# The causal mask moves from a TensorE matmul into VectorE's search for the maxima, and two normalisations move to GpSimd

### Which function is being tuned?

```python
x = x + layernorm(attn(layernorm(x)))
x = x + layernorm(ffn(layernorm(x)))          # router, top-2 of 8 experts, gelu, gated sum

def attn(x):
    q, k, v = ...                              # einsum with Wq, Wk, Wv, per head
    scores = einsum('bhse,bhte->bhst', q, k)
    scores = where(causal, scores / sqrt(E), -inf)
    out = einsum('bhst,bhte->bhse', softmax(scores), v)
    y = x + heads(out) @ Wo
    return (y - mean(y)) * rsqrt(var(y) + 1e-3) * gamma + beta
```

### What does the change do?

The mask becomes an f32 tile of 256 columns, zeros and then the triangle. PE no longer adds it with two matmuls per pair. VectorE adds it in four instructions per pair, one per head and block, each of which writes the negated masked scores back to PSUM and gives the minimum of them; the exponential takes them with a scale of -1. The semaphore for the maxima is split by head. For all batches but the last, the two normalisations of the layer tail (before gamma and beta, and after) are done by GpSimd.

```diff
-        mask = sb("mask", [P, 2, P], BF16)
+        mask = sb("mask", [P, S])
...
-        mx = sem("mx")
+        mx = [sem(f"mx{k}") for k in range(2)]
...
                 for k, r in heads:
-                    mm(SC[par][:, k, EARLY_Q], qk[r, 0, 0:P], qk[r, 1, 0:P], start=False, stop=False,
-                       skip_group_check=True)
-                for k, r in heads:
-                    last = mm(SC[par][:, k, P:S + P], ident_bf[:], mask[:].rearrange("p n t -> p (n t)"),
-                              start=False, stop=True, skip_group_check=True)
+                    last = mm(SC[par][:, k, EARLY_Q], qk[r, 0, 0:P], qk[r, 1, 0:P], start=False, stop=True,
+                              skip_group_check=True)
                 last.then_inc(s_mm, 1)
...
             def maxima(p, par):
                 dve.wait_ge(s_mm, p + 1)
-                v.tensor_reduce(nmax[:, par, 2:4], SC[par][:, :, EARLY_Q], AX_X, ALU.max, negate=True)
-                v.tensor_reduce(nmax[:, par, 0:2], SC[par][:, :, LATE_Q], AX_X, ALU.max, negate=True).then_inc(mx, 1)
+                for k in range(2):
+                    for n, (cols, m) in enumerate(((EARLY_Q, mask[:, P:S]), (LATE_Q, mask[:]))):
+                        at_q = 2 * (1 - n) + k
+                        last = v.tensor_tensor_reduce(SC[par][:, k, cols], SC[par][:, k, cols], m, -1.0, -MASKED,
+                                                      ALU.add, ALU.min, nmax[:, par, at_q:at_q + 1])
+                    last.then_inc(mx[k], 1)
...
-                        if j == 6:
-                            finish(b - 1)
...
-                        if j == 3:
-                            first_norm(b - 1)
...
             def exps(p, par, k):
-                act.wait_ge(mx, p + 1)
+                act.wait_ge(mx[k], p + 1)
                 a.activation(prob[:, par, k, 0:P], SC[par][:, k, EARLY_Q], ACT.Exp,
-                             bias=nmax[:, par, 2 + k:3 + k], accum_out=den[:, par, 2 + k:3 + k])
+                             scale=-1.0, bias=nmax[:, par, 2 + k:3 + k], accum_out=den[:, par, 2 + k:3 + k])
...
+            def normalise(kind, dst, src):                     # GpSimd
+                for t in range(T):
+                    last = q.tensor_scalar(dst[:, t, :], src[:, t, :], mv[kind][:, t, 0:1], rstd[kind][:, t:t + 1],
+                                           ALU.subtract, ALU.mult)
+                return last
...
                 inverse_root("a", T, att_eps, b + 1)
                 if not is_last(b):
+                    pool.wait_ge(sem("rstd_a"), b + 1)
+                    normalise("a", z1, att).then_inc(sem("z1_done"), 1)
...
                 inverse_root("z", T, ln_eps, b + 1)
                 if not is_last(b):
+                    pool.wait_ge(sem("rstd_z"), b + 1)
+                    normalise("z", z3, z2).then_inc(sem("z3_done"), 1)
```

More of the change, by code:

```diff
@@ L83, in sandwich_kernel @@
         ident = sb("ident", [P, P])
-        ident_bf = sb("ident_bf", [P, P], BF16)
-        mask = sb("mask", [P, 2, P], BF16)
+        mask = sb("mask", [P, S])
         half = sb("half", [P, GT])
@@ L435, in _ @@
             qk_proj(0)
-            pe.wait_ge(sem("mask_ok"), 1)
             pe.wait_ge(qk_sb, 1)
@@ L723, in _ @@
             v.tensor_tensor(wv_lo[:], wv_in[:], wv_hi[:].bitcast(F32), ALU.subtract).then_inc(sem("wv_ok"), 1)
+            dve.wait_ge(sem("mask_ok"), 1)
             maxima(0, 0)
@@ L760, in batch @@
                         if j == 2:
-                            first_norm(b - 1)
+                            last_first_norm()
                         if j == 3:
@@ L764, in batch @@
                         if j == 5:
-                            finish(b - 1)
+                            last_finish()
                     if there(b) and there(b, -1):
@@ L881, in attention_stats, with last_first_norm @@
                 layer_stats("a", att, T, b + 1)
[L883 to L890, removed]
+            def last_first_norm():
+                dve.wait_ge(sem("rstd_a"), B)
+                normalise("a", z1, att, T)
+                dve.drain()
+                v.tensor_tensor(z2[:], z1[:], gamma_t[:], ALU.mult)
+                dve.drain()
+                v.tensor_tensor(z2[:], z2[:], beta_t[:], ALU.add).then_inc(sem("z2_done"), 1)
             def second_stats(b):
@@ L894, in second_stats, with last_finish @@
                 layer_stats("z", z2, T, b + 1)
[L896 to L902, removed]
+            def last_finish():
+                dve.wait_ge(sem("rstd_z"), B)
+                normalise("z", z3, z2, T)
+                dve.drain()
+                dve.wait_ge(sem("x_res_ld"), 16 * B)
+                v.tensor_tensor(x1[:, at(B - 1, T, T), :], x_res[:], z3[:], ALU.add).then_inc(sem("x1_done"), 1)
             dve.wait_ge(sem("consts_ok"), 1)
@@ L1066, in exps @@
             def exps(p, par, k):
-                act.wait_ge(mx, p + 1)
+                act.wait_ge(mx[k], p + 1)
                 a.activation(prob[:, par, k, 0:P], SC[par][:, k, EARLY_Q], ACT.Exp,
-                             bias=nmax[:, par, 2 + k:3 + k], accum_out=den[:, par, 2 + k:3 + k])
+                             scale=-1.0, bias=nmax[:, par, 2 + k:3 + k], accum_out=den[:, par, 2 + k:3 + k])
                 a.activation(prob[:, par, k, P:3 * P], SC[par][:, k, LATE_Q], ACT.Exp,
-                             bias=nmax[:, par, k:k + 1], accum_out=den[:, par, k:k + 1]).then_inc(exp_done[k], 1)
+                             scale=-1.0, bias=nmax[:, par, k:k + 1], accum_out=den[:, par, k:k + 1])\
+                    .then_inc(exp_done[k], 1)
             def pT0_copy(p):
@@ L1206, in _ @@
             pool.wait_ge(sem("ident_ok"), 1)
-            q.tensor_copy(ident_bf[:], ident[:])
-            q.affine_select(out=mask[:], in_=mask[:], compare_op=ALU.is_ge, fill=MASKED, base=0,
-                            pattern=[[0, 2], [-1, P]], channel_multiplier=1).then_inc(sem("mask_ok"), 1)
+            q.affine_select(out=mask[:, P:S], in_=mask[:, P:S], compare_op=ALU.is_ge, fill=MASKED, base=0,
+                            pattern=[[-1, P]], channel_multiplier=1).then_inc(sem("mask_ok"), 1)
             def inverse_root(kind, tiles, eps, n):
```

### What did one profiled run look like?

One profiled execution on the slowest core, in us unless ns is written; L12 is line 12 of the kernel. 1 busy time (PEld: TensorE's weight loads), 2 busy tenths in 40 slices (PEclk: granted clock), 3 DMA queues, 4 the chain that ended last, 5 costly groups with the idle time before them and its releaser, 6 DMA issues.

```text
span 811.4 us, 19170 instructions
## 1 busy us (share of the span) xinstructions
PE 748.5 (92%) x5936; PEld 614.8 (76%) x5937; DVE 621.2 (77%) x2357; ACT 528.7 (65%) x1739; POOL 266.9 (33%) x397
## 2 busy tenths in 40 slices
PE   4899999999999999999999999999878789999965
PEld 3787777887878788787878878787767678888941
DVE  3678898988888898888888888888967565555526
ACT  4677777877777777877777787877645434444415
POOL 3005334133231313323131332313125544344425
PEclk9999999999999999999999999999989999999978
DMA  8230000000000000000000000000011222222146
GB/s 199 91 89 8 8 8 22 14 22 18 12 21 8 22 14 22 18 11 22 8 21 15 21 15 14 22 1 22 5 41 57 61 76 60 60 59 59 56 143 188
DMA packets 51623, 33.14 MB, mean 41 GB/s; under 512 B 10960, under 2 KB 48336, under 8 KB 51536
## 3 DMA queue, kind: packets, MB, share of 16 engines
q1 hardware_dynamic: 46608, 22.73, 10.7%
q0 software_dynamic: 4352, 9.05, 3.1%
q10 hardware_dynamic: 576, 0.27, 0.1%
HBM read 19.81 MB, written 12.22 MB: 39 GB/s over the span
## 4 chain that ended last, share of the span: by engine, by line
PE 77%; ACT 8%; DVE 6%; issue 3%; another core or an unknown queue 2%; DMA 1%; DVEq 1%; ACTq 0%; POOL 0%; POOLq 0%; SPq 0%
PE PT1O L411 11%; PE SC L397 9%; PE A L417 6%; PE M L376 5%; PE M L378 5%; PE M L377 5%; PE SC L403 4%; PE PT L581 4%; PE A L592 4%; PE SC L592 3%; PE PT L424 3%; PE SC L400 3%; PE PT L425 3%; PE PT1O L428 3%; PE SC L376 2%
## 5 line engine op out<-in xcount | busy, mean ns | idle before, releaser
L1064 ACT ACTIVATE qk<-M 128x512 f32<-128x512 f32 x128 | 76.7, 599 | 129.3 <-PE M L378 129.3
L1070 ACT ACTIVATE prob<-SC,nmax 128x256 f32<-128x256 f32 x256 | 126.0, 492 | 0.0
L411 PE MATMUL PT1O<-pT,v_sb 128*64 128x256 f32 (+1 forms) x1024 | 112.7, 340 | 13.2 <-issue 8.1
L411 PEld LDWEIGHTS PT1O<-pT,v_sb 128*64 128x64 f32 x1024 | 66.1, 137 | 56.2 <-issue 23.5
L702 DVE TENSOR_SCALAR prob<-prob,rden 128x256 f32<-128x256 f32 x256 | 101.6, 397 | 9.1
L1277 POOL DMA_INDIRECT expert_rows<-v_sb,got x72 | 69.6, 966 | 90.0 <-ACT v_sb L1153 85.1
L1068 ACT ACTIVATE prob<-SC,nmax 128x128 f32<-128x128 f32 x256 | 97.0, 379 | 0.0
L397 PE MATMUL SC<-qk 64*128 64x256 f32 x512 | 91.5, 435 | 0.8 <-ACT qk L1064 0.8
L1008 DVE COPY hidT<-PT 128x512 f32<-128x512 f32 x72 | 49.8, 691 | 53.8 <-PE PT L581 45.6
L1270 POOL DMA_INDIRECT sent_rows<-rec,slot x64 | 63.7, 996 | 72.6 <-DVE slot L858 54.5
L696 DVE TENSOR_REDUCE nmax<-SC 128x2 f32<-128x512 f32 x128 | 87.2, 681 | 0.0
(11 more groups left out here) (182 smaller groups left out, 1862.2 us busy)
## 6 DMA issues: line engine op xcount, KB each, us to landing
got<-sent_rows SPq DMA_DIRECT2D x72, 66.0 KB
w_in<-expert_rows SPq DMA_DIRECT2D x16, 256.0 KB, 3.7
x_in<-L_attn_x SPq DMA_DIRECT2D x16, 128.0 KB, 2.1
w_in<-L_ffn_w SPq DMA_DIRECT2D x1, 2048.0 KB, 12.3
x_res<-L_attn_x SPq DMA_DIRECT2D x16, 128.0 KB, 2.1
w_sb<-L_ffn_w SPq DMA_DIRECT2D x8, 256.0 KB, 4.4
out<-y_out SPq DMA_DIRECT2D x8, 256.0 KB, 2.3
expert_rows<-v_sb,got POOLq DMA_INDIRECT x72
```

The source lines that it names most:

```text
L411: last = mm(O[k * E:(k + 1) * E, cols], v_sb[:, t, h * E:(h + 1) * E], src[:, k, :], start=(t == 0), stop=(t == 1), skip_group_check=True)
L1064: a.activation(qk[:], M[:].rearrange("p (i s) -> p i s", i=2), ACT.Copy).then_inc(qk_sb, 1)
L1070: a.activation(prob[:, par, k, P:3 * P], SC[par][:, k, LATE_Q], ACT.Exp, bias=nmax[:, par, k:k + 1], accum_out=den[:, par, k:k + 1]).then_ ...
```

### How fast was the old version?

| | before |
|---|---|
| time, median of 3 runs | 810.33 us (810.08 to 811.54) |
| profiled execution, its own time | 813.21 us |
| its span in the profile | 811.4 us |
| PE busy | 748.5 us, 92% |
| VectorE (DVE) busy | 621.2 us, 77% |
| ScalarE (ACT) busy | 528.7 us, 65% |
| GpSimd (POOL) busy | 266.9 us, 33% |

### What happened to the run time?

Run time went up by 2.3%.

| | before | after |
|---|---|---|
| time, median of 8 runs each | 810.49 us (809.18 to 812.91) | 829.17 us (827.83 to 831.43) |
| ratio to before, 95% interval | | 1.0228 (1.0212 to 1.0243) |
| span of the profiled execution | 811.4 us | 827.9 us |

The account below looks back on a forecast made before the run. VectorE was to bound the kernel: a net 0.35 to 0.55 us more work makes a pair about 4.5 us, 0.06 us more, times 128 some 8 us. Forecast 818 us, range 798 to 838.

Parts of the forecast that it names:

- VectorE would set the pace: In attention, VectorE at 4.5 us per pair paces the kernel, since PE's product with the values waits for its copy.
- The masking operations would cost 0.5 to 0.7 us more per pair: Attention maxima on VectorE: four masking operations with accumulator reads replace two reductions, 0.5 to 0.7 us more per pair.
- VectorE's gaps would fit into 4.5 us: VectorE in attention: 4.2 to 4.4 us busy per pair, 4.5 us with gaps between dependent small operations.
- PE would give back 19 us if it alone set the pace: Two mask matmuls per pair leave PE, a 0.15 us slot: about 19 us over 128 pairs, up to 27 us.
- The other way that the forecast named: Accumulator reads cost nothing, gaps close, PE keeps pace at 4.3 us a pair: about 795 us; chance of faster 0.32.
- The four normalisations on GpSimd would give VectorE 0.17 us per pair back: Layer tail: four normalisations of 0.342 us per eight pairs leave VectorE for GpSimd, giving back 0.17 us per pair.

### Why the direction was right and the size wrong

The forecast was 8 us slower, in a range that held the measured time; the kernel became 18.7 us slower (ratio 1.0228, interval 1.0212 to 1.0243). Two causes were shown. The larger is the mask on VectorE: 12.2 us of the loss with that part alone. The other is that GpSimd's layer-norm work now runs beside a VectorE operation and stretches it: 10 us of the loss went when that operation was moved. Without that collision GpSimd's help saves about 3.5 us, so that 12.2 - 3.5 + 10 is the whole loss.

*VectorE would set the pace.* This held, but not because VectorE was full: in the changed kernel it was idle for 11.6% of a window of attention. What counts is that PE's product with the values waits for a copy that VectorE makes behind the maxima. With the mask alone on VectorE, and the normalisations where they had been, the kernel took 822.55 us against 810.39 us: 12.2 us of the 18.7. PE gives back some 10 us for its two matmuls (801.42 us against 811.32 us with the mask left out), and VectorE takes some 23 us. That it is mostly VectorE's time was shown by an operation without use in the masking's place: without any mask, one 200-column reduction more per pair, 0.26 us, brought 16 to 17 of these 23 us back (817.49 us), and 1.07 of the 1.17 us per batch in batches 2 to 14. The rest, some 6 us, was not taken apart. With the mask alone on VectorE, PE's busy share in a window of attention fell from 98.2% to 94.4%.

*The masking operations would cost 0.5 to 0.7 us more per pair.* Too much. From the first start to the next instruction the maxima took 0.94 us before and 1.23 us after, so 0.29 us more. The forecast added durations, whose ends overlap the next start, and 0.05 to 0.1 us for each accumulator read; the reads last 141 ns, but the next operation starts as they start.

*VectorE's gaps would fit into 4.5 us.* Here the sum contradicts its own reading. VectorE's free 0.58 us per pair were taken for gaps that mostly stay, but 4.2 to 4.4 us of work came to 4.5 us "with its gaps", which leaves 0.1 to 0.3 us; with the 0.41 us that were no listed wait it would have been 4.6 to 4.8 us. In batches 2 to 14 a pair went from 35.70/8 = 4.46 us to 37.12/8 = 4.64 us, 0.18 us more where the forecast had 0.06. At 88.45% busy, as in the window from 300 to 400 us, that is 4.10 us of work and 0.54 us free: less work than forecast, and the free time stayed.

*PE would give back 19 us if it alone set the pace.* The matmuls alone were worth some 10 us. Why the rest of the slots brought nothing was not taken apart; PE was not alone in setting the pace. (The other way that the forecast named, 4.3 us a pair, comes to 792 us by its own numbers, not 795.)

*The four normalisations on GpSimd would give VectorE 0.17 us per pair back.* This is the step that failed, in its sign: it counted what VectorE saves and put nothing for what GpSimd's work would then lie beside. VectorE did lose the work, but with this part alone the kernel took 816.42 us against 810.39 us, 6 us slower. Since GpSimd no longer waits for VectorE between its inverse root and gamma, its chain runs a turn earlier, and gamma and beta fall on VectorE's normalisation of the next input. That one rose from 341 to 846 ns, twice per batch, right before the copy that PE waits for; turn 2 of a batch grew from 4.34 to 5.54 us. Moving only this normalisation one turn later gave 10 us back (819.0 us). Without this collision, GpSimd's help was worth about 3.5 us: 819.0 against 822.55 us with the normalisations on VectorE.

The sum came nearer than its terms deserved, and that is luck. Without the collision the loss is 8.6 us, close to the 8 us of the forecast, but the masking's slot was taken too long and the gaps too short, and the two errors pointed opposite ways; the collision was not in it at all.

The Trainium skill, "SBUF — State Buffer", section "SBUF: two separate sides", says that GpSimd and certain VectorE operations share one pair of ports as an exclusive lock, held for a whole instruction by whichever starts first. For GpSimd's two-input operations the trace agrees on the waiting: the addition of beta ran from 400.23 to 400.95, and the second normalisation of the next input ended at 401.04. It does not show that the first to start wins: this normalisation's record starts at 400.16, before beta's, and it waited all the same.

The trace before already held the sign of it, in a normalisation of 256 columns of probabilities that took 0.85 us against a median of 0.354, beside an addition on GpSimd:

```profile
406.33 0.73 POOL L1261 TENSOR_TENSOR x<-x_res,z 128x256 f32<-128x256 f32 x1 [4.33 <-DVE z L674]
406.36 0.85 DVE L702 TENSOR_SCALAR prob<-prob,rden 128x256 f32<-128x256 f32 x1
```

The masking operations, which read and write PSUM, hardly stretched: in the changed kernel one of 256 columns, at 412.74 beside the same addition on GpSimd from 412.63 to 413.36, took 0.46 us, where the mean is 0.465; one of 128 columns just before it took 0.36 us against 0.318.

### What carries over to other kernels?

When an operation moves to another engine, ask not only what the old engine saves but when the new one's chain will now run, and which operations of the other engine it will then lie beside. Measure what a stretch costs from its first start to the next instruction's start, not by adding durations. Here one engine was at 98% and the next at 87%, and a mask that cost the second 0.29 us more per pair lost more there than the first gave back. Whether it is the time that costs, or the form of the operation, is tested by an operation of about the same length whose result nothing uses.

### What did the runs show of the hardware?

GpSimd's normalisation of 128 x 128 numbers, one input with a subtraction and a multiplication by per-row values, took longer than its two-input operations on twice as many. The changed kernel's GpSimd groups, 300 to 500 us (busy us, mean ns, idle before):

```profile
L1217 POOL TENSOR_SCALAR z<-z,mv_z,rstd_z 128x128 f32<-128x128 f32 x12 | 9.4, 794 | 0.6
...
L1255 POOL TENSOR_TENSOR z<-z,gamma_t 128x256 f32<-128x256 f32 x5 | 3.6, 727 | 0.4
```

VectorE needed 342 ns for the same normalisation, 2.3 times less.

Beside this GpSimd operation VectorE's normalisation of the probabilities was stretched, but did not wait for its end. From the changed kernel's timeline in turn 5 (start us, us, instruction):

```profile
410.98 1.57 POOL L1217 TENSOR_SCALAR z<-z,mv_z,rstd_z 128x128 f32<-128x128 f32 x2
411.08 0.49 DVE L703 TENSOR_SCALAR prob<-prob,rden 128x256 f32<-128x256 f32 x1
411.49 0.37 DVE L705 TENSOR_SCALAR prob<-prob,rden 128x128 f32<-128x128 f32 x1
```

The first of the two GpSimd operations lasts about 0.79 us, to 411.77, and VectorE's ended at 411.57, after 0.49 us in place of 0.35. A lock held for the whole instruction, as the page of the Trainium skill named above has it, does not fit this row; the measurement decides, and how the two share their access in this case stays open. This stretching falls into turn 5, which grew from 4.19 to 4.73 us, and to 4.37 us with the mask alone on VectorE; how much of the rest is this stretching was not taken apart.
